# A mixture-of-experts and attention kernel: the last chunk's projections are reordered, the row split and the placement sort are moved forward

## The chip, the cores and the metric

The kernel runs on one core of a Trainium2 chip, in one launch. The metric is the device time of one execution in microseconds (us). A core has five engines that run their own instruction streams and meet at semaphores: TensorE (PE, matrix products into the eight PSUM banks), VectorE (DVE), ScalarE (ACT), GpSimd (POOL) and SyncE (SP, which here only issues DMAs). DMAs are issued by the queues of SP, ACT and POOL.

## What is computed

Two blocks over 2048 tokens of width 256. Each normalises x, computes an attention-like part s and a gate g, and returns x + s * g.

```
# block 0: linear attention with cumulative sums; ternary gate (not touched by the change)
# block 1
xn = layernorm(x)
q, k, v = split(xn @ qkv_w.T + qkv_b)            # 16 heads of 16
scores = q k / 4 + slope[h] * (k_pos - q_pos), causal softmax, @ v, @ out_w.T + out_b
logits = xn @ gate_w.T + gate_b                  # 8 experts
top_vals, top_idx = top_k(logits, 2); routing = softmax(top_vals)
out = sum over experts e of weight_e * ((glu(xn @ w1[e].T + b1[e])) @ w2[e].T + b2[e])
x = x + s * silu(out)
```

## The kernel before

Tokens stand in 16 tiles of 128 (NT), in four chunks of 512 (NC = 4, TC = 4 tiles a chunk). The work of block 1 has two stages that matter here.

The projection stage is the loop over the chunks on TensorE (L1348 to L1377), ACT (L730 to L752), DVE (L1052 to L1061) and SP (L394 to L403). Of every chunk TensorE first projects queries and keys (24 products, four banks m = 0 to 3), transposes the next chunk, and then projects values and expert logits of the four tiles (one product with the bias row, L1374, and six of `pairs`, L1272, for each tile). Queries and keys are split into three bfloat16 parts: ACT writes part 0, TensorE subtracts it from the bank (`take_part`), ACT writes part 1, and so on, 12 `part` activations a chunk. ACT also copies the values and logits out (`values`, L721 and L722). `high` and `low` split the transposed rows into two float16 halves, XTH and XTL, the tile XT. SP writes the parts to HBM (L399) and loads them back, spread over the rows of OPS (`first_load` for heads 0 and 1, chunk by chunk; `load(2)` and `load(3)` for the next two heads).

DVE ranks each token's logits (`rank`, five operations a chunk) and then runs `sort`, a chain of 28 small operations, each of which waits for the one before. Three counts along the chain matter: MARKED = 3 (the chosen experts are marked, TensorE can count them in `count_tokens`), PLACED = 21 (every token has its row in the expert buffer, SLOT), SORTED = 28.

Once PLACED, POOL scatters the tokens' rows, each as two float16 halves of 256, to their two places in HBM (`scatter`, two indirect DMAs a tile, 32 in all, L575). The rows come from XR, a view of XT that is written after all projections have read XT: ACT writes the high halves (L772, eight operations), POOL subtracts for the low halves (L566, eight operations).

The attention stage is one long software-pipelined loop of STEPS = 684 steps n on every engine (L1516 on TensorE). For every tile, `score_a` computes scores, and DVE takes row maxima of them (`reduce_a`, L1174). From step LEAD = 44 on, `score_b` computes the transposed scores of the tile 44 steps back, ACT takes the exponential (L806), and `values` multiplies with v (L1470). `score_b` of a chunk needs the finished row maxima as three rows of its operand. These go from DVE (`row_maxima`) over POOL (`maxima(m)`, five small operations, L548 to L556) and TensorE (`turn_maxima(m)`, L1478) to ACT (`max_rows`, `rows_out`). TensorE runs its steps in order. It waits for `maxima(0)` at step 12, for `maxima(1)` at step 28, for `maxima(2)` at step 52 and for `maxima(3)` at step 84, for these are the steps n of `TURN_AT`, five after the last tile of a chunk. Expert blocks run inside the same loop from step 92.

POOL works in program order too. In the kernel before its order is: subtractions, `maxima(0)`, then, once PLACED, scatters of tiles 0 to 3, `maxima(1)`, tiles 4 to 9, `maxima(2)`, tiles 10 to 15, `maxima(3)`.

DVE interleaves the last chunk's ranks and the sort with `reduce_a`, two operations of the chain a step (L1222).

Of the kernel before, what the change touches and what calls it, by code (L numbers as in the profile page):

```python
# [18 lines left out]
P = 128  # L19
# [86 lines left out]
def build(nc, x, w_qkv0, w_out0, w_ffn, b_ffn, w_qkv1, b_qk1, b_v1, w_out1, b_out1, slopes, pos_rows, pick,  # L106
          masks, ident, sel, table, gate_w, gate_b, w1, b1, w2, b2, out):
    ctx = ExitStack()
    with ctx:
# [92 lines left out]
        xt16 = XT[:, :, :, :].rearrange("p a k s -> p (a k s)")  # L202
        XR = xt16.rearrange("p (t a d) -> p t a d", t=NT, a=2)
        xt32 = xt16.bitcast(F32)
# [121 lines left out]
        def _(sp):  # L326
# [81 lines left out]
            for m in range(4):  # L408
                sp.wait_ge(parts_out[m], 16 * NC)
            load(2)  # L410
            load(3)
# [49 lines left out]
        def _(pool):  # L461
# [101 lines left out]
            head_values(1)  # L563
            for r in range(NT // 2):
                pool.wait_ge(xr_high, r + 1)
                pool.tensor_tensor(XR[:, 2 * r:2 * r + 2, 1, :], XN[:, 2 * r:2 * r + 2, :],  # L566
                                   XR[:, 2 * r:2 * r + 2, 0, :], ALU.subtract).then_inc(xr_low, 1)
            head_values(2)
            head_values(3)

            def scatter(tiles):

                for t in tiles:
                    for a in range(2):
                        pool.indirect_dma_start(  # L575
                            out=x_rows, out_offset=bass.IndirectOffsetOnAxis(ap=SLOT[:, a, t:t + 1], axis=0),
                            in_=XR[:, t, :, :].rearrange("p a d -> p (a d)"), in_offset=None).then_inc(x_scattered, 16)

# [11 lines left out]

            maxima(0)
            pool.wait_ge(sorting, PLACED)
            pool.wait_ge(xr_low, NT // 2)
            pool.wait_ge(rows_zero, 16 * (SLOTS * BLOCKS // P // 2))
            scatter(range(0, 4))
            maxima(1)
            scatter(range(4, 10))
            maxima(2)
            scatter(range(10, NT))
            maxima(3)  # L600

# [26 lines left out]
        def _(act):  # L628
# [95 lines left out]
            def part(m, j):  # L724

                scale = 1 / WS if m >= 2 else HD ** -0.5 / WS
                return act.activation(QP[m][:, j, :], PS[2 + m][:, :], ACT.Identity, scale=scale, bias=BQK[:, m:m + 1])

            act.wait_ge(gsplit, 1)
            for c in range(NC):  # L730
                for m in range(4):
                    act.wait_ge(qk_ps, 4 * c + m + 1)
                    wait(act, parts_out[m], 16 * c)
                    if c == 0 and m == 0:
                        act.wait_ge(rows_kept[0], 32)
# [12 lines left out]
                values(c, (0, 1))  # L748
# [3 lines left out]
                values(c, (2, 3))  # L752
            def gate_tanh(b, f):
# [15 lines left out]

            act.wait_ge(v_ps, NT)  # L770
            for r in range(NT // 2):
                act.activation(XR[:, 2 * r:2 * r + 2, 0, :], XN[:, 2 * r:2 * r + 2, :], ACT.Copy).then_inc(xr_high, 1)  # L772
            act.wait_ge(sorting, GAP)
# [68 lines left out]
        def _(dve):  # L842
# [184 lines left out]
            def rank(c, k):  # L1027
# [21 lines left out]
                ins.then_inc(ranked, 1)  # L1049

            norm_apply(1, NC)
            for c in range(NC):  # L1052
# [4 lines left out]
                if c == 0:  # L1057
                    scale_biases()
                if c:
                    for k in range(5):  # L1060
                        rank(c - 1, k)  # L1061


            def glu(b, f):
# [144 lines left out]
            def end_product(n):  # L1209
# [4 lines left out]
                                         ALU.mult).then_inc(fin_b, 1)  # L1214

            for n in range(STEPS):
                if n < TOTAL:
                    reduce_a(n)
                    ended = ends_of(n)
                    if ended is not None:  # L1220
                        row_maxima(ended)
                for k in (2 * n, 2 * n + 1):  # L1222
                    if k < 5:
                        rank(NC - 1, k)
                    elif k < 5 + SORTED:
                        sort(k - 5)
                for f in range(2):
# [26 lines left out]
        def _(pe):  # L1254
# [86 lines left out]
            def take_part(m, j):  # L1341

                return mm(PS[2 + m][:, :], MASK[:, 4 + m // 2, :], QP[m][:, j, :], start=False, stop=True, skip_group_check=True)

            pe.wait_ge(wq1l, 2)
            pe.wait_ge(cast_in, 32)
            pe.wait_ge(relus, 4 * NC)
            for c in range(NC):  # L1348
                pe.wait_ge(xth, KK * (NC + c) + KK)
                pe.wait_ge(xtl, KK * (NC + c) + KK)  # L1350
                for m in range(4):
                    wait(pe, qk_p2, 4 * c - 3 + m)
# [9 lines left out]
                cols = slice(2 * D, 3 * D + E)  # L1362
                for t in range(TC):
                    tile = TC * c + t
                    bank = PS[6 + tile % 2][:, 0:D + E]
                    if tile == 0:
                        pe.wait_ge(gate_mid, 2 * NC)
                    if tile >= 2:
                        pe.wait_ge(lg_copied, tile - 1)
                    if t == 2:  # L1370
                        for m in range(4):
                            pe.wait_ge(qk_p1, 4 * c + m + 1)
                            take_part(m, 1).then_inc(qk_s2, 1)
                    mm(bank, ONE1[0:1, 1, :], BROW[0:1, 2 * D:], start=True, stop=False)  # L1374
                    pairs(bank, [lambda k: WQH[:, k, cols], lambda k: WQL[:, k, cols]], x_tile(c, t), False,
                          first=False).then_inc(v_ps, 1)

# [21 lines left out]

            def count_tokens():  # L1400

                pe.wait_ge(sorting, MARKED)
                pe.wait_ge(gate_mid, 2 * NC)
                pe.wait_ge(lg_copied, NT)
                marks = HOT[:, :, :].rearrange("p e t -> p (e t)")
                mm(PS[6][:, 0:P], MASK[:, 3, :], marks, start=True, stop=True)
                mm(PS[6][:, P:2 * P], ONEB[:, 0:P], marks, start=True, stop=True).then_inc(count_ps, 1)

            pe.wait_ge(qk_p2, 4 * NC)
            pe.wait_ge(lg_copied, NT)  # L1410

# [104 lines left out]
            for n in range(STEPS):  # L1516
                if n < TOTAL:
                    score_a(n)
                if n == 6:
                    count_tokens()  # L1520
                if n == LEAD:
# [106 lines left out]
```

## Time and profile before

| | us |
|---|---|
| median of three runs | 920.29 |
| lowest and highest | 918.25 and 923.57 |
| the profiled execution, device time | 922.75 |
| its span, first to last instruction | 920.9 |

The span is 1.85 us shorter than the device time of the same execution. Busy shares of the span:

| engine | busy us | share |
|---|---|---|
| PE | 797.2 | 87% |
| DVE | 610.9 | 66% |
| ACT | 477.0 | 52% |
| POOL | 225.5 | 24% |

A busy share is a mean over the whole program. The change touches the stretch from about 174 to 261 us, so the rows of that stretch are the ones to read, engine by engine. A row of the timeline gives the start, the duration (of a merged group, where "x" counts its instructions), engine, line, operation, operands, and in brackets how long the engine had been idle and which instruction ended the wait. The granted clock (PEclk) is 1.00 at 2.4 GHz and 0.50 at 1.2 GHz.

### The profile page before, as it was taken

How to read it: one execution, taken by the hardware profiler on the slowest of the kernel's cores; microseconds unless marked ns; L12 is line 12 of the kernel's file. 1: busy time of each engine (PE TensorE's matmuls, PEld its weight loads, DVE VectorE, ACT ScalarE, POOL GpSimd, SP SyncE). 2: the span in 40 equal slices, each digit the busy share in tenths (PEclk: the TensorE clock that was granted, in tenths of full speed). 3: DMA queues.
4: the chain of work that ended last, by engine and by line, in shares of the span. 5: the costliest groups of instructions: out<-in, count | busy, mean ns of one | idle time of the engine just before them, and what ended most of it. 6: DMA issues, size and time to landing. Idle time of an engine off the chain costs nothing.

```text
span 920.9 us, 13676 instructions
## 1 busy us (share of the span) xinstructions
PE 797.2 (87%) x4894; PEld 383.7 (42%) x4894; DVE 610.9 (66%) x1176; ACT 477.0 (52%) x991; POOL 225.5 (24%) x337
## 2 busy tenths in 40 slices
PE   3465856995699999999999999999999998989986
PEld 1243433442133454445444544544444453333443
DVE  5999998226876666667667667666766766974211
ACT  2355313754056656655565565556555655646540
POOL 2747875205670000000000000000000004730111
PEclk9788877887599999999999999999999999979995
DMA  9703121333433252235335322523632222330011
GB/s 299 255 1 103 57 93 46 115 116 109 137 134 110 64 118 88 65 90 114 92 88 119 98 65 85 116 78 91 117 113 64 82 73 59 99 132 1 23 35 34
DMA packets 78003, 86.97 MB, mean 94 GB/s; under 512 B 34293, under 2 KB 61416, under 8 KB 77544
## 3 DMA queue, kind: packets, MB, share of 16 engines
q1 hardware_dynamic: 72120, 74.83, 28.1%
q0 software_dynamic: 3328, 9.38, 3.3%
q10 hardware_dynamic: 2488, 1.89, 0.7%
q8 instruction: 39, 0.64, 0.3%
q14 instruction: 28, 0.23, 0.1%
HBM read 40.34 MB, written 28.31 MB: 75 GB/s over the span
## 4 chain that ended last, share of the span: by engine, by line
PE 63%; DVE 16%; issue 8%; POOL 6%; ACT 5%; ACTq 1%; DMA 1%; POOLq 0%; DVEq 0%
PE bank L1470 14%; PE bank L1448 10%; PE bank L1428 10%; PE bank L1386 7%; PE bank L1396 5%; PE bank L1485 3%; PE bank L1272 3%; DVE PR L956 3%; POOL XT L586 3%; POOL x_rows L575 2%; ACT PR L806 2%; PE bank L1315 2%; PE bank L1511 2%; DVE PM L1174 2%; DVE ACC L860 2%
## 5 line engine op out<-in xcount | busy, mean ns | idle before, releaser
L1174 DVE TENSOR_REDUCE PM<-bank 128x1 f32<-128x512 f32 (+3 forms) x640 | 364.7, 604 | 178.1 <-PE bank L1431 141.9
L806 ACT ACTIVATE PR<-bank 128x512 f32<-128x512 f32 (+3 forms) x640 | 328.2, 534 | 275.8 <-PE bank L1448 154.3
L1428 PE MATMUL bank<-OPS 108*128 108x512 bf16 (+3 forms) x640 | 231.7, 367 | 11.9 <-DVE PM L1174 11.2
L1448 PE MATMUL bank<-OPS 111*128 111x512 bf16 (+3 forms) x640 | 225.6, 356 | 12.3 <-ACT PR L806 9.1
L1470 PE MATMUL bank<-PR,VS 128*17 128x512 f32 (+3 forms) x1280 | 156.0, 539 | 2.0 <-ACT PR L806 0.4
L548 POOL TENSOR_TENSOR NP<-NM,NIL 128x8 bf16<-128x8 f32 x32 | 7.7, 241 | 484.7 <-DVE NM L1182 484.6
L1428 PEld LDWEIGHTS bank<-OPS 108*128 108x128 bf16 x640 | 64.7, 101 | 98.5 <-DVE PM L1174 75.4
L1448 PEld LDWEIGHTS bank<-OPS 111*128 111x128 bf16 x640 | 62.7, 98 | 88.7 <-ACT PR L806 67.3
L1386 PE MATMUL bank<-WB 128*128 128x256 f16 x552 | 91.0, 273 | 1.0
L1386 PEld LDWEIGHTS bank<-WB 128*128 128x128 f16 x552 | 47.8, 100 | 42.2 <-issue 21.2
L1431 PE MATMUL bank<-MASK 128*128 128x128 bf16 x256 | 58.0, 227 | 0.0
L1315 PE MATMUL bank<-VV,YT 128*128 128x256 f32 x64 | 24.0, 556 | 38.2 <-DVE YT L960 38.2
L1451 PE MATMUL bank<-MASK 128*128 128x128 bf16 x256 | 56.7, 222 | 0.0
L1396 PE MATMUL bank<-WB,YT 128*128 128x256 f32 x184 | 45.9, 392 | 0.0
L1272 PE MATMUL bank<-XT,VV 128*128 128x512 f16 x144 | 34.6, 403 | 12.4 <-issue 10.9
L1485 PEld LDWEIGHTS bank<-SEL,U 128*128 128x128 f32 x256 | 31.8, 195 | 25.0 <-issue 22.5
L1396 PEld LDWEIGHTS bank<-WB,YT 128*128 128x128 f32 x184 | 33.1, 189 | 20.5 <-issue 11.8
L1470 PEld LDWEIGHTS bank<-PR,VS 128*17 128x17 f32 x1280 | 21.3, 95 | 47.1 <-issue 19.9
L1315 PEld LDWEIGHTS bank<-VV,YT 128*128 128x128 f32 x64 | 18.4, 296 | 43.2 <-issue 39.1
L1485 PE MATMUL bank<-SEL,U 128*128 128x34 f32 x256 | 35.4, 284 | 0.8 <-ACT U L795 0.8
L575 POOL DMA_INDIRECT x_rows<-XT,SLOT x32 | 31.0, 969 | 13.2 <-issue 9.1
L586 POOL DMA_INDIRECT XT<-y_rows,SLOT x32 | 31.2, 975 | 10.0 <-issue 8.5
(172 smaller groups left out, 911.6 us busy)
## 6 DMA issues: line engine op xcount, KB each, us to landing
WB<-W SPq DMA_DIRECT2D x23, 512.0 KB, 3.6
x_rows<-PR SPq DMA_DIRECT2D x23, 256.0 KB, 3.9
WB<-in_w SPq DMA_DIRECT2D x23, 256.0 KB, 3.5
y_rows<-XT SPq DMA_DIRECT2D x23, 256.0 KB, 2.8
OPS<-qk_parts SPq DMA_DIRECT2D x28, 192.0 KB
OPS<-qk_parts SPq DMA_DIRECT2D x28, 128.0 KB
W<-in_w SPq DMA_DIRECT2D x6, 512.0 KB, 6.1
qk_parts<-WB SPq DMA_DIRECT2D x8, 384.0 KB, 3.4
```

The source lines that it names most:

```text
L586: pool.indirect_dma_start(out=GB[:, n % GATHERS, a, :], out_offset=None, in_=y_rows, in_offset=bass.IndirectOffsetOnAxis(ap=SLOT[:, a, t:t ...
L806: act.activation(PR[:, tile % RING, off:CH], PS[2 + tile % 2][:, off:CH], ACT.Exp).then_inc(b_exped, 1)
L1174: dve.tensor_reduce(PM[:, c % 2, j, xq, gg:gg + 1], bank[:, 0:width], AX.X, ALU.max).then_inc(a_reduced, 1)
L1272: done = mm(out, w if weight_first else d, d if weight_first else w, start=first and k == 0 and j == 0, stop=last and k == KK - 1 and j == 2)
L1315: last = mm(PS[6 + r][:, D * q:D * q + D], OT0[:, k, P * (2 * r + q):P * (2 * r + q) + P], WO0[:, k, :], start=k == 0, stop=k == KK - 1)
L1386: last = mm(PS[5][:, SLOTS * part:SLOTS * part + SLOTS], W1B[b % 2][:, wp, col:col + P], XB[b % 2][:, dp, k, :], start=j == 0, stop=j == 5)
L1396: last = mm(PS[7][:, D * q:D * q + D], YT[:, b % 2, f, P * q:P * q + P], W2B[b % 2][:, f, :], start=f == 0, stop=f == KK - 1)
L1428: last = mm(bank[:, 0:width], OPS[0:ROWS_A, h % 4, 0, P * (TC * a + xq):P * (TC * a + xq) + P], OPS[0:ROWS_A, h % 4, 1, CH * gg:CH * gg + ...
L1431: last = mm(bank[:, P * xq:P * xq + P], MASK[:, 0, :], MASK[:, 2, :], start=False, stop=True)
L1448: last = mm(bank[:, off:CH], OPS[0:ROWS_B, h % 4, 1, P * k:P * k + P], OPS[0:ROWS_B, h % 4, 0, CH * b + off:CH * b + CH], start=True, stop ...
L1470: last = mm(PS[4][32 * n:32 * n + HD + 1, off:CH], VS[:, (2 * p + j) % 4, k, :], PR[:, (first + n) % RING, off:CH], start=b > 0 and k0 == ...
L1485: last = mm(PS[7][:, wide * q:wide * q + wide], U[:, m % 2, P * q:P * q + P], SEL[:, :], start=True, stop=True)
```

## The change

It does the following, with nothing else altered:

- In the last chunk (c = 3), TensorE and ACT do values and logits of all four tiles first, then queries and keys. `count_tokens` follows directly on the last query and key products, ahead of the last chunk's `take_part` calls, and no longer stands at step 6 of the loop.
- The float16 rows are made chunk by chunk, in XT's own columns of that chunk. `rows_high(c - 1)` (two ACT operations) stands behind part 0 of chunk c, for the last chunk behind all parts. `rows_low` moves from POOL to DVE (two operations a chunk): chunks 0 and 1 in the projection loop, chunks 2 and 3 behind PLACED.
- DVE does the last chunk's ranks and `sort` up to PLACED before the loop, then `rows_low(2)` and `rows_low(3)`, then `sort` up to EXPERTS_KNOWN = 24, and the last four inside the loop from step 4.
- POOL: no subtractions; scatters of tiles 0 to 3, `maxima(0)`, tiles 4 to 8, `maxima(1)`, tiles 9 to 15, `maxima(2)`, `maxima(3)`. A scatter waits for its own rows only.
- SP waits for all 32 scatters before `load(2)` and `load(3)`.

```diff
@@ SP
                 sp.wait_ge(parts_out[m], 16 * NC)
+            sp.wait_ge(x_scattered, 16 * 2 * NT)
             load(2)
             load(3)
@@ POOL
-            for r in range(NT // 2):
-                pool.wait_ge(xr_high, r + 1)
-                pool.tensor_tensor(XR[:, 2 * r:2 * r + 2, 1, :], XN[:, 2 * r:2 * r + 2, :],
-                                   XR[:, 2 * r:2 * r + 2, 0, :], ALU.subtract).then_inc(xr_low, 1)
 ...
                 for t in tiles:
+                    pool.wait_ge(xr_low, t // 2 + 1)
 ...
-            maxima(0)
             pool.wait_ge(sorting, PLACED)
-            pool.wait_ge(xr_low, NT // 2)
             pool.wait_ge(rows_zero, 16 * (SLOTS * BLOCKS // P // 2))
             scatter(range(0, 4))
+            maxima(0)
+            scatter(range(4, 9))
             maxima(1)
-            scatter(range(4, 10))
+            scatter(range(9, NT))
             maxima(2)
-            scatter(range(10, NT))
             maxima(3)
@@ ACT
+            def rows_high(c):
+
+                act.wait_ge(v_ps, TC * c + TC)
+                for r in range(2):
+                    act.activation(XT[:, r, :, CH * c:CH * c + D], XN[:, TC * c + 2 * r:TC * c + 2 * r + 2, :],
+                                   ACT.Copy).then_inc(xr_high, 1)
             for c in range(NC):
+                if c == NC - 1:
+                    values(c, range(TC))
 ...
                 if c + 1 < NC:
                     high(c + 1, KK * NC)
+                if c:
+                    rows_high(c - 1)
 ...
+            rows_high(NC - 1)
@@ DVE
+            def rows_low(c):
+
+                for r in range(2):
+                    dve.wait_ge(xr_high, 2 * c + r + 1)
+                    dve.tensor_tensor(XT[:, r, :, CH * c + D:CH * c + 2 * D], XN[:, TC * c + 2 * r:TC * c + 2 * r + 2, :],
+                                      XT[:, r, :, CH * c:CH * c + D], ALU.subtract).then_inc(xr_low, 1)
 ...
+            for k in range(PLACED):
+                sort(k)
+            rows_low(NC - 2)
+            rows_low(NC - 1)
+            for k in range(PLACED, EXPERTS_KNOWN):
+                sort(k)
             for n in range(STEPS):
 ...
-                for k in (2 * n, 2 * n + 1):
-                    if k < 5:
-                        rank(NC - 1, k)
-                    elif k < 5 + SORTED:
-                        sort(k - 5)
+                if EXPERTS_KNOWN <= n + EXPERTS_KNOWN - 4 < SORTED:
+                    sort(n + EXPERTS_KNOWN - 4)
@@ PE
+                if c == NC - 1:
+                    project_values(c, range(TC))
                 for m in range(4):
                     wait(pe, qk_p2, 4 * c - 3 + m)
 ...
                 if c + 1 < NC:
                     transposes(c + 1, NC)
+                else:
+                    count_tokens()
```

## Rows read from the trace of the kernel before

**Rows 1.** Page, part 2: 40 slices of the span, busy tenths and granted clock.
```profile
PE   3465856995699999999999999999999998989986
PEclk9788877887599999999999999999999999979995
```

**Rows 2.** Chain that ended last, 255 to 262 us: start, duration, what.
```profile
258.43 0.96 POOL x_rows L575
...
260.89 0.22 PE bank L1478
```

**Rows 3.** Timeline of PE around the attention loop's `turn_maxima` calls.
```profile
244.49 0.27 PE L1478 MATMUL bank<-MASK,NP 128*24 128x128 bf16 x1 [3.34 <-POOL NP L556]
...
252.92 0.58 PE L1448 MATMUL bank<-OPS 111*128 111x512 bf16 x1
...
260.89 0.22 PE L1478 MATMUL bank<-MASK,NP 128*24 128x128 bf16 x1 [0.68 <-POOL NP L556]
...
814.97 0.27 PE L1478 MATMUL bank<-MASK,NP 128*24 128x128 bf16 x1 [2.75 <-POOL NP L556]
```

**Rows 4.** Timeline of POOL, 215 to 246 us.
```profile
215.35 9.87 POOL L566 TENSOR_TENSOR XT<-ACC,XT 128x512 f16<-128x512 f32 x8
...
232.95 1.15 POOL L575 DMA_INDIRECT x_rows<-XT,SLOT  x1 [4.07 <-DVE SLOT L1149]
...
242.03 0.96 POOL L575 DMA_INDIRECT x_rows<-XT,SLOT  x1 [0.30 <-issue]
244.49 0.99 POOL L575 DMA_INDIRECT x_rows<-XT,SLOT  x1 [0.15 <-issue]
```

**Rows 5.** Timeline of PE in the projections, 179 to 212 us.
```profile
179.08 0.84 PE L1343 MATMUL bank<-WB,MASK 128*128 128x512 bf16 x2 [1.73 <-ACT LG L722]
...
201.11 5.34 PE L1272 MATMUL bank<-XT,WB 128*128 128x512 f16 x24
...
211.26 0.71 PE L1374 MATMUL bank<-BROW,ONE 1*128 1x264 f32 x2
211.90 0.85 PE L1272 MATMUL bank<-WB,XT 128*128 128x264 f16 x6
```

**Rows 6.** Timeline of ACT, 176 to 219 us.
```profile
176.64 2.04 ACT L688 ACTIVATE W<-PR 128x1024 f16<-128x1024 f32 x2
...
214.54 4.25 ACT L772 ACTIVATE XT<-ACC 128x512 f16<-128x512 f32 x8
```

**Rows 7.** Timeline of DVE: ranks with POOL idle, then beside POOL's subtractions, then the sort.
```profile
195.89 0.42 DVE L1042 TENSOR_TENSOR U<-LG 128x256 f32<-128x256 f32 x1
...
215.72 1.26 DVE L1042 TENSOR_TENSOR U<-LG 128x256 f32<-128x256 f32 x1
...
226.27 0.42 DVE L1127 TENSOR_TENSOR_SCAN U<-PR,bank 128x128 f32<-128x128 f32 x1
...
232.47 0.18 DVE L1149 CAST SLOT<-U 128x32 int32<-128x32 f32 x1
...
245.22 8.55 DVE L1174 TENSOR_REDUCE PM<-bank 128x1 f32<-128x256 f32 x16 [2.75 <-PE bank L1431]
```

**Rows 8.** Windows, PE alone: window, its length, busy (instructions), granted clock, DMA share, GB/s.
```profile
179.00:180.00 1.00, 0.92 (x3) 0.66 0.00 0
...
189.00:190.00 1.00, 1.00 (x4) 0.72 0.13 39
...
257.00:258.00 1.00, 1.00 (x7) 0.59 0.50 184
...
814.00:815.00 1.00, 0.03 (x1) 0.60 0.54 152
...
824.00:825.00 1.00, 1.00 (x11) 0.78 0.00 0
```

**Rows 9.** Timeline of SP's queue.
```profile
278.26 0.76 SPq L425 DMA_DIRECT2D WB<-W  x1
...
324.40 4.29 SPq L372 DMA_DIRECT2D OPS<-qk_parts  x6
```

More of the change, by code:

```diff
@@ L202, in build @@
         xt16 = XT[:, :, :, :].rearrange("p a k s -> p (a k s)")
-        XR = xt16.rearrange("p (t a d) -> p t a d", t=NT, a=2)
         xt32 = xt16.bitcast(F32)
@@ L576, in scatter @@
                             out=x_rows, out_offset=bass.IndirectOffsetOnAxis(ap=SLOT[:, a, t:t + 1], axis=0),
-                            in_=XR[:, t, :, :].rearrange("p a d -> p (a d)"), in_offset=None).then_inc(x_scattered, 16)
+                            in_=XT[:, t % TC // 2, t % 2, CH * (t // TC):CH * (t // TC) + CH], in_offset=None).then_inc(x_scattered, 16)
             def gather(first, last):
@@ L747, in _ @@
                     high_parts(E // 2 - 1)
-                values(c, (0, 1))
+                if c + 1 < NC:
+                    values(c, (0, 1))
                 for m in range(4):
@@ L751, in _ @@
                     part(m, 2).then_inc(qk_p2, 1)
-                values(c, (2, 3))
+                if c + 1 < NC:
+                    values(c, (2, 3))
+            rows_high(NC - 1)
             def gate_tanh(b, f):
@@ L768, in gate_linear @@
                                bias=BB[:, b % 2, 0, f:f + 1]).then_inc(gate_read, 1)
-            act.wait_ge(v_ps, NT)
-            for r in range(NT // 2):
-                act.activation(XR[:, 2 * r:2 * r + 2, 0, :], XN[:, 2 * r:2 * r + 2, :], ACT.Copy).then_inc(xr_high, 1)
             act.wait_ge(sorting, GAP)
@@ L1058, in _ @@
                     scale_biases()
+                elif c + 1 < NC:
+                    rows_low(c - 1)
                 if c:
@@ L1061, in _ @@
                         rank(c - 1, k)
+            for k in range(5):
+                rank(NC - 1, k)
             def glu(b, f):
@@ L1343, in take_part, with project_values, count_tokens @@
                 return mm(PS[2 + m][:, :], MASK[:, 4 + m // 2, :], QP[m][:, j, :], start=False, stop=True, skip_group_check=True)
+            def project_values(c, tiles):
+                cols = slice(2 * D, 3 * D + E)
+                for t in tiles:
+                    tile = TC * c + t
+                    bank = PS[6 + tile % 2][:, 0:D + E]
+                    if tile == 0:
+                        pe.wait_ge(gate_mid, 2 * NC)
+                    if tile >= 2:
+                        pe.wait_ge(lg_copied, tile - 1)
+                    mm(bank, ONE1[0:1, 1, :], BROW[0:1, 2 * D:], start=True, stop=False)
+                    pairs(bank, [lambda k: WQH[:, k, cols], lambda k: WQL[:, k, cols]], x_tile(c, t), False,
+                          first=False).then_inc(v_ps, 1)
+            def count_tokens():
+                pe.wait_ge(sorting, MARKED)
+                pe.wait_ge(gate_mid, 2 * NC)
+                pe.wait_ge(lg_copied, NT)
+                marks = HOT[:, :, :].rearrange("p e t -> p (e t)")
+                mm(PS[6][:, 0:P], MASK[:, 3, :], marks, start=True, stop=True)
+                mm(PS[6][:, P:2 * P], ONEB[:, 0:P], marks, start=True, stop=True).then_inc(count_ps, 1)
             pe.wait_ge(wq1l, 2)
@@ L1360, in _ @@
                     take_part(m, 0).then_inc(qk_s1, 1)
[L1362 to L1376, printed above, removed]
+                if c + 1 < NC:
+                    project_values(c, (0, 1))
+                for m in range(4):
+                    pe.wait_ge(qk_p1, 4 * c + m + 1)
+                    take_part(m, 1).then_inc(qk_s2, 1)
+                if c + 1 < NC:
+                    project_values(c, (2, 3))
             def up(b, f, part, j):
@@ L1398, in down @@
                 last.then_inc(ye_ps, 1)
[L1400 to L1407, printed above, removed]
             pe.wait_ge(qk_p2, 4 * NC)
-            pe.wait_ge(lg_copied, NT)
             def score_a(tile):
@@ L1518, in _ @@
                     score_a(n)
-                if n == 6:
-                    count_tokens()
                 if n == LEAD:
```

## The prediction

> **What bounds the kernel now.** I read the page's slices first: TensorE is busy to nine tenths or more from the twelfth slice on, except in slices 10 and 11, and there its clock is at half speed [rows 1]. So once the attention loop runs at its pace, nothing but TensorE's own work counts, and what a change of the stage before is worth is read from the moment at which TensorE passes a fixed point of the loop. The chain of waits gives that point. It runs along POOL's scatters to 259.39, over `maxima(2)`, and enters TensorE at 260.89, at step 52, and stays with TensorE's stream afterwards [rows 2]. The timeline of TensorE shows the two waits: 3.34 us at step 28, until 244.49, and 0.68 us at step 52, until 260.89. Between them lie 260.89 - 0.68 - 244.49 = 15.7 us of steps 28 to 52 with hardly a hole [rows 3]. I take the time at which step 52's turn runs as the measure. Its shift is the shift of the end, as long as nothing later waits.
>
> **What sets 260.89.** POOL's timeline: the first scatter starts at 232.95, released by SLOT, and the eighth at 242.03. A scatter is thus 0.96 us and 0.30 us to the next, 1.265 us; `maxima(1)` and the turn take from 242.99 to 244.49 on TensorE, 1.5 us [rows 3, 4]. Call the first scatter's start S. Eight scatters end at S + 10.0, the turn of step 28 comes at S + 11.5, twelve more scatters and `maxima(2)` give S + 27.9 = 260.9, as measured.
>
> **In the changed order** the same prices give: scatters of tiles 0 to 3 end at S' + 10.0; `maxima(0)`, 1.5, S' + 11.5; ten scatters for tiles 4 to 8, 12.4, S' + 23.9; `maxima(1)` and the turn of step 28 at S' + 25.4; fourteen scatters, 17.6; `maxima(2)` and the turn of step 52 at S' + 44.5. All of the sort's gain goes into S', and 16.6 us of it are given back, since 32 scatters instead of 20 now stand ahead of step 52. The balance is (S' + 44.5) - (S + 27.9) = S' - 216.4.
>
> **S', step by step.** First the ACT operations inserted in the chunks. `rows_high` is 2 x 0.53 = 1.06 us (4.25 us for eight [rows 6]). In chunk 1 ACT is late already: TensorE waits 1.73 us for the logits' copy behind the weight copies of 2.04 us [rows 5, 6]. The 1.06 us delays that copy, but `take_part` 1 no longer stands behind it (four products, about 1.6 us at the slow clock, which came after 179.08). Net about -0.5 us. In chunk 2 `rows_high(1)` delays the copy that tile 10 and then tile 12 wait for, by about 1 us. So the last chunk's first value product starts at about 201.6, where the query and key products started at 201.11 [rows 5]. Four tiles at 1.42 us (a bias product, six products of 0.85 us that overlap a little [rows 5]) end at 207.3, and the last logits are copied by 207.8. Before, they came after the queries and keys and the parts.
>
> Five ranks: 0.42 us each with POOL idle, but 1.26 us beside POOL's subtractions [rows 7]. These are gone (9.87 us on POOL, [rows 4]), so I take 0.42 plus 0.04 between two, 2.3 us, to 210.1. Sort 0 to 7 are eight such small operations: between 2.4 us, by the durations without POOL, and 5 us, as measured beside it. I take 2.8, the near end, to 212.9. `count_tokens` comes on TensorE after the query and key products (5.34 us [rows 5]), 207.3 + 5.3 = 212.6, and is done at 213.1. So the two meet, and the count is what sort 8 waits for. Sort 8 to 20, thirteen operations, are 3.55 us of duration between 226.27 and 232.65, where maxima stood between them [rows 7]; alone and each waiting for the one before, some 4.0 us, to 217.0. With 0.3 us to the first scatter, S' = 217.3. It is 15.6 us earlier than 232.95. The balance at step 52 is 217.3 - 216.4 = +0.9 us.
>
> **What else moves, and its cover.** Queries and keys of the last chunk end later: without values between them the chain of 12 ACT parts of about 0.6 us and `rows_high(2)` runs from 208.7 to 218.9, so the loop's first score is at about 219 instead of 214.7. DVE has `rows_low(2)` and `rows_low(3)` to do, 4 x 0.7 us, the last of them waiting for `rows_high(3)` (two more ACT operations), and behind them in its order three sort operations and `reduce_a`: it starts on maxima at about 221.7. Who waits for that is `maxima(0)`, not needed before S' + 10 = 227.3, and step 28. Maxima cost 0.53 us each (8.55 us for 16 [rows 7]); with the wait of step 12 until S' + 11.5 = 228.8, DVE and TensorE are at step 28 at about 236.5, and POOL lets them on at S' + 25.4 = 242.7. So 6 us of cover; without it each us here would cost one. The turn of step 28 is 1.8 us earlier than 244.49, TensorE is at step 52 at 242.7 + 15.7 = 258.4, and waits there until 261.8: 3.4 us instead of 0.7.
>
> POOL's `head_values` stand earlier and ahead of S'. Removing the subtractions from POOL costs nothing and gains only what DVE's operations gain. The moved loads: SP holds `load(2)` and `load(3)` until the last scatter has landed. Before, the last was issued at S + 41.9 and SP went on at 278.26 [rows 9]; by the same 3.4 us after its start the last scatter of the new order (S' + 42) lets SP go on at 262.7. Two loads are about 2 x 4.8 us of issue (six parts of one took 4.29 us [rows 9]), until 272.3, landed by 276 to 278. Heads 2 and 3 are needed at step 80, which TensorE passed some 22.5 us after step 52, now about 284. Cover 6 us. The first expert block's fetch stands behind them in SP's queue, at 272.3, and was at 278.26: earlier. Both at nothing.
>
> **The clock.** The trace shows the same wait once more: at 812.2 TensorE stood 2.75 us for `maxima` behind POOL's gathers, until 814.97 [rows 3]. The clock fell within that wait and came back only in the window at 824 [rows 8]. After the wait of 1.73 us at 179.08 it fell to half as well, until 189.6 [rows 5, 8]. Before the change the wait of step 52 (0.68 us) leaves the clock at full speed, which it had reached at 257.6 [rows 3, 8]. A wait of 3.4 us there will probably let it fall. Price: about 7.5 to 9 us at half speed after the wait, in a stretch where TensorE had nine tenths of its time filled, so 3.0 to 4.7 us lost; lower bound zero, if it does not fall. I take 3.6, as the nearest row is that of 814.97.
>
> **Sum.** +0.9 + 3.6 = +4.5 us. On the profiled execution's own 922.75 us that is 927.3; this execution lay 2.5 us above the median of the runs, and on the median it is 920.3 + 4.5 = 924.8 us.
>
> **Rivals.**
> (1) The clock holds through the wait of step 52. Against it are the rows of 179.08 and 814.97; for it, that part of the wait's length depends on S' alone. Time 920.3 + 0.9 = 921.2.
> (2) The clock does not fall at 179.7, since in the new order TensorE has four `take_part` products in that gap. The last two value tiles of chunk 1 and the query and key products of chunk 2 then run at full speed. That is up to 4 us off S'; the parts' DMAs, for which ACT waits next, take back perhaps 1. S' is then about 214.3, and with the fall at step 52 the sum is -2.1 + 3.6 = +1.5, 921.8; without it 918.2.
> (3) Slower: DVE's `rows_low` operations, two SBUF operands each, run just as POOL writes the first scatters, and hold them back, as POOL's subtractions and DVE's ranks held each other (0.42 against 1.26 us [rows 7]). It decides if a scatter cannot proceed beside such an operation; then four of 0.7 us go onto POOL's chain: 924.8 + 2.8 = 927.6. Against it: DVE did sort operations of two SBUF operands beside the first scatters in the kernel before, with the scatters still 1.265 us apart [rows 4]. The Trainium skill (SBUF — State Buffer, section Who interferes with whom) says that a VectorE instruction with two SBUF inputs contends with a GpSimd instruction that reads SBUF, and infers that descriptor generation is spared by it; by its first half this rival would be the forecast, and the scatter rows bear out the second.
> (4) Faster: POOL's chain does not bind. If a scatter's 1.265 us had been lengthened by the loads that ran beside it, and were 1.15 or less without them, the turn of step 52 would be ready by 258.4 and TensorE's own path would decide: 258.4 - 260.9 = -2.5 us, no stall, no fall, 917.8. Against it: the distance was the same for all scatters, whatever the DMAs did.
>
> **How the numbers follow.** The forecast has 0.55, its own range 922.5 to 927 (S' by 1 us either way, the clock 3.0 to 4.7). Rival 1 has 0.17, rival 2 0.15, rival 3 0.07, rival 4 0.06. The single runs of before spread over 5.3 us, about as much as one such stretch of slow clock more or less, so that a measurement tells 0.5% or 4.6 us from no change, hardly less. Range 918.8 to 928: it leaves out part of rivals 2 and 4 and the upper edge of rival 3. The forecast's 4.5 us lies on the border of 0.5%: not quite half of it and rival 3 make slower 0.37; half of rival 4 and the clock-holding part of rival 2 make faster 0.09; the rest, 0.54, is within 0.5%.
>
> **What would show it.** First scatter at 216 to 219; turn of step 28 at about 243; turn of step 52 within 1 us of 262, with a wait of about 3 us released by POOL's maxima; a half-speed stretch of 7 to 10 us behind it; no wait at step 80; SP's `load(2)` at about 263. Wrong if TensorE's wait at step 52 is under 1 us, if scatters are not 1.265 us apart, or if S' is off by more than 2 us.

## The result

| | us |
|---|---|
| kernel before, median of 22 runs (lowest, highest) | 920.64 (913.28, 923.97) |
| changed kernel, median of 22 runs (lowest, highest) | 924.94 (922.82, 928.65) |
| ratio, with 95% interval | 1.0054 (1.0035 to 1.0072) |
| profiled execution of the changed kernel, device time and span | 922.57 and 920.8 |

The change costs 0.54%, 4 to 5 us, close to the forecast. The profile shows that it does so in another way than the prediction held likely. S' stands, as in the prediction, for the start of the first scatter in the kernel at hand.

The profiled execution of the changed kernel, 922.57 us, lies just below the lowest of its 22 runs, and that of the kernel before lay above its median, so the two spans are equal, 920.8 and 920.9. Read apart, they still show where the time moved. A timeline row gives start, duration, engine, line, operation, and in brackets the idle time before it and what ended it. This is POOL in the changed kernel, to be held against [rows 4]:

```profile
210.12 1.31 POOL L572 DMA_INDIRECT x_rows<-XT,SLOT  x1 [7.50 <-DVE SLOT L1168]
...
219.74 0.96 POOL L572 DMA_INDIRECT x_rows<-XT,SLOT  x1 [0.30 <-issue]
...
222.20 0.99 POOL L572 DMA_INDIRECT x_rows<-XT,SLOT  x1 [0.15 <-issue]
...
233.61 0.96 POOL L572 DMA_INDIRECT x_rows<-XT,SLOT  x1 [0.30 <-issue]
...
236.08 0.98 POOL L572 DMA_INDIRECT x_rows<-XT,SLOT  x1 [0.15 <-issue]
...
252.54 0.96 POOL L572 DMA_INDIRECT x_rows<-XT,SLOT  x1 [0.30 <-issue]
```

The scatters start at 210.12, 22.8 us earlier than in the profile of the kernel before, and from the fourth on keep their distance of 1.265 us. Not all of the 22.8 us are the change's doing: 2.3 us lie ahead of the stretch that it touches, and some 5 us are TensorE's clock in that stretch, which differed between the two executions (more on this behind the experiments). The last starts at S' + 42.4. TensorE's timeline shows what became of it, against [rows 3] and [rows 5]; L1508 is `turn_maxima`, L1458 `score_a`, L1294 the query and key products, L1377 the bias product of a value tile:

```profile
177.79 0.71 PE L1377 MATMUL bank<-BROW,ONE 1*128 1x264 f32 x2 [1.84 <-ACT LG L718]
...
180.53 5.34 PE L1294 MATMUL bank<-XT,WB 128*128 128x512 f16 x24
...
194.41 0.68 PE L1377 MATMUL bank<-BROW,ONE 1*128 1x264 f32 x2 [0.18 <-ACT LG L718]
...
199.96 5.34 PE L1294 MATMUL bank<-XT,WB 128*128 128x512 f16 x24
...
222.10 0.28 PE L1508 MATMUL bank<-MASK,NP 128*24 128x128 bf16 x1 [2.71 <-POOL NP L556]
...
236.07 0.27 PE L1508 MATMUL bank<-MASK,NP 128*24 128x128 bf16 x1 [6.13 <-POOL NP L556]
...
255.00 0.22 PE L1508 MATMUL bank<-MASK,NP 128*24 128x128 bf16 x1 [3.14 <-POOL NP L556]
...
282.43 0.29 PE L1458 MATMUL bank<-OPS 108*128 108x128 bf16 x1 [4.18 <-DMA OPS<-qk_parts]
```

Steps 12, 28 and 52 wait for POOL's maxima, as predicted: 2.71, 6.13 and 3.14 us, and step 52 passes at S' + 44.9. It passes at 255.00, 5.9 us earlier than before. Most of the lead goes at step 80: TensorE stands 4.18 us, until 282.43, for a load of OPS. No wait for a load stood at that place in the kernel before, whose steps 80 and 84 (`turn_maxima` of chunk 3) are these:

```profile
283.61 0.22 PE L1428 MATMUL bank<-OPS 108*128 108x128 bf16 x1
...
287.24 0.23 PE L1478 MATMUL bank<-MASK,NP 128*24 128x128 bf16 x1
```

The changed kernel passes step 84 at 287.81. Against the kernel before it is 5.9 us ahead at step 52, loses 0.5 us up to step 80 and 4.2 us in the wait there, and another 1.8 us up to step 84, since the clock fell to its lower level in that wait (at 280.2) and was back at 287.1. So 5.9 us are lost with the wait at step 80 and behind it. The chain of waits runs through it (start, duration, what):

```profile
252.54 2.40 DMA x_rows<-XT,SLOT
255.02 0.31 SPq L362
...
262.94 2.58 SPq L371
265.56 16.82 DMA OPS<-qk_parts
282.43 0.29 PE bank L1458
```

SP goes on when the last scatter has landed and issues the two loads from 255.02 to 267.67. The last of their transfers lands 27.4 us after the first issue.

### The profile page after: what moved, and what is told of

Read it like the earlier page. It is cut to its first block, busy times and chain, and to the rows that moved or that the text cites. A ratio compares the mean times of both kernels' runs of the same rounds, so it can differ in the third digit from the quotient of the medians.

```text
span 920.8 us, 13671 instructions
## 1 busy us (share of the span) xinstructions
PE 792.5 (86%) x4894; PEld 383.0 (42%) x4894; DVE 612.6 (67%) x1184; ACT 476.7 (52%) x991; POOL 219.0 (24%) x329
## 4 chain that ended last, share of the span: by engine, by line
PE 59%; DVE 14%; issue 8%; POOL 7%; ACT 7%; DMA 3%; SPq 1%; ACTq 1%; POOLq 0%; DVEq 0%
PE bank L1500 13%; PE bank L1478 10%; PE bank L1458 9%; PE bank L1426 7%; PE bank L1436 5%; PE bank L1515 3%; POOL x_rows L572 3%; DVE PR L963 3%; POOL XT L583 3%; PE bank L1294 3%; ACT PR L813 2%; PE bank L1541 2%; DMA OPS<-qk_parts 2%; ACT U L802 1%; PE bank L1337 1%
## 5 line engine op out<-in xcount | busy, mean ns | idle before, releaser
L1458 PE MATMUL bank<-OPS 108*128 108x512 bf16 (+3 forms) x640 | 229.7, 364 | 11.7 <-DVE PM L1193 5.3
L1458 PEld LDWEIGHTS bank<-OPS 108*128 108x128 bf16 x640 | 64.7, 101 | 95.1 <-DVE PM L1193 65.8
L1294 PE MATMUL bank<-XT,VV 128*128 128x512 f16 x144 | 36.9, 421 | 13.3 <-DVE XT L875 12.4
```

Of the source, the lines that this page charges most:

```text
L1294: done = mm(out, w if weight_first else d, d if weight_first else w, start=first and k == 0 and j == 0, stop=last and k == KK - 1 and j == 2)
L1458: last = mm(bank[:, 0:width], OPS[0:ROWS_A, h % 4, 0, P * (TC * a + xq):P * (TC * a + xq) + P], OPS[0:ROWS_A, h % 4, 1, CH * gg:CH * gg + ...
```

## The experiments

Theory A, after this profile: the two moved loads need some 27 us from first issue to last landing, and hold step 80. Since both step 52 and the loads hang on the last scatters, they do so whatever S' is. Rivals: the wait at step 52 is the whole loss, as predicted (B); or the loads themselves are short and what stands behind them in the queue slows them (C).

**The loads beside the scatters again.**

```diff
-            sp.wait_ge(x_scattered, 16 * 2 * NT)
             load(2)
             load(3)
```

> The changed kernel without SP's wait for the scatters: load(2) and load(3) are issued beside the scatters again, as in the kernel before; all else of the change stays. Theory A (the moved loads hold TensorE 4.2 us at step 80, and the clock falls in that wait): the wait at step 80 is gone, the loads start near 236 and have landed well before step 80, the time falls by 4 to 6 us against the changed kernel, to 919 to 921. Rival B (the prediction's: the wait of step 52 behind 32 scatters is the whole loss, and the loads are covered): the wait at step 80 moves elsewhere and the time stays within 1.5 us of the changed kernel, 924 to 926. Both expect the wait of step 52 to stay at about 3 us.

Measured 919.25 us (916.73 to 922.21); ratio to the kernel before 0.9988 (0.9959 to 1.0017), no difference. Against the changed kernel's 1.0054 the line of SP is worth about 6 us. That is the size of what the profiles show behind it, the wait at step 80 with the slow clock after it (5.9 us above, 6.8 us in the repeat below). SP and TensorE in this kernel:

```profile
241.77 12.87 SPq L371 DMA_DIRECT2D OPS<-qk_parts  x6
```
```profile
256.63 0.22 PE L1507 MATMUL bank<-MASK,NP 128*24 128x128 bf16 x1 [3.35 <-POOL NP L555]
```

The wait at step 80 is gone, the wait at step 52 stands at 3.35 us, and the first scatter was at 211.77, so step 52 is again at S' + 44.9. B falls as the whole account.

**That line alone, in the kernel before.**

```diff
+            sp.wait_ge(x_scattered, 16 * 2 * NT)
             load(2)
             load(3)
```

> The kernel before with one line of the change alone: SP waits for the last scatter ahead of load(2) and load(3). The last scatter lands at about 278; step 80 was passed at 283.1. Theory A (two loads take some 27 us from the first issue to the last landing, since each transfer runs on few DMA engines): TensorE waits at step 80 until about 305, 22 us, and the time rises by 21 to 25 us, to 942 to 946. Rival C (a pair of loads lands in 13 to 15 us, as the prediction took it, and the wait in the changed kernel is due to the expert blocks' transfers behind them): waits until about 292, 9 us, 929 to 932.

Measured 945.08 us (943.65 to 945.85), ratio 1.027 (1.0223 to 1.0316), in the range of A. SP's first issue and TensorE's step 80:

```profile
278.89 0.31 SPq L363 DMA_DIRECT2D OPS<-position_rows  x1
```
```profile
306.01 0.29 PE L1429 MATMUL bank<-OPS 108*128 108x128 bf16 x1 [20.65 <-DMA OPS<-qk_parts]
```

27.1 us between them, about as in the changed kernel. This is the price of a pair of loads issued behind the scatters. The kernel before hid the pair in 46 us: it issued it from 237.6 on and needed it at 283.6. The issues of its second load there, without SP's wait:

```profile
242.25 12.16 SPq L372 DMA_DIRECT2D OPS<-qk_parts  x6
```

Beside the scatters a pair takes longer than 27 us (33.8 us in a later experiment, which moves the ONEB rows), so the kernel before had less to spare than 46 - 27 = 19 us; when its pair landed, its trace does not show.

**Why a pair takes 27 us: the same bytes in transfers of 16 rows.** (Changed kernel, SP's wait kept; the count that TensorE waits for changed accordingly.)

```diff
-                        rows = HD * parts_of * times_of
-                        src = parts[side, first:first + parts_of, HD * h:HD * h + HD, :]
-                        if times_of > 1:
-                            src = src.broadcast_to([times_of, HD, S])
-                        sp.dma_start(OPS[row:row + rows, h % 4, side, :], src).then_inc(...)
-                        row += rows
+                        for part in list(range(first, first + parts_of)) * times_of:
+                            src = parts[side, part, HD * h:HD * h + HD, :]
+                            sp.dma_start(OPS[row:row + HD, h % 4, side, :], src).then_inc(...)
+                            row += HD
```

> The changed kernel with SP's wait kept; every load's six transfers are cut into twelve of 16 rows each, the same bytes to the same rows (13 issues a head instead of 7). Theory A (transfers whose outer dimension is 3 or 2 run on few DMA engines, and one engine's queue sets the landing): each transfer spreads over 16 engines, the pair of loads lands within 3 us of its last issue, 17 to 20 us after SP goes on, before step 80, the wait of 4.2 us is gone, and the time is 919 to 921 as in e1_no_load_wait. Rival C (bytes or the expert blocks behind set the landing): the wait stays at 4 us or grows, since the issues take longer, and the time is 924 to 928.

Measured 917.9 us (914.46 to 922.53; 919 to 921 was expected), ratio 0.999 (0.996 to 1.0021): the wait at step 80 is gone though SP still waits for the scatters. SP's queue shows the twelve transfers a head:

```profile
258.81 5.78 SPq L369 DMA_DIRECT2D OPS<-qk_parts  x12
...
265.08 5.42 SPq L369 DMA_DIRECT2D OPS<-qk_parts  x12
```

The windows of the two kernels tell the difference (window, its length, PE busy, granted clock, share of the 16 DMA engines, GB/s). First the changed kernel, near the end of its loads; then this one, after its last issue at 270.5:

```profile
275.00:276.00 1.00, 1.00 (x7) 1.00 0.13 53
...
280.00:281.00 1.00, 0.00 (x0) 0.62 0.13 53
281.00:282.00 1.00, 0.00 (x0) 0.50 0.13 49
```
```profile
271.00:272.00 1.00, 1.00 (x12) 1.00 0.23 66
272.00:273.00 1.00, 0.97 (x6) 1.00 0.05 16
```

A share of 0.13 is the work of two of sixteen engines, at 53 GB/s together, for microseconds on end: the loads end on such a tail. Cut into 16-row transfers they are done within 2.5 us of the last issue, 14.5 us after the first. The Trainium skill (DMA: Bandwidth & Descriptors, section Why a DMA increments its semaphore by 16 and not by 1) says that a transfer is divided over the largest number of engines, up to 16, that divides the slowest dimension on both sides, and on SP's kind of queue over the lowest-numbered ones. With outer dimensions of 3 and 2 that is three and two engines, always the same. The windows agree with it in the share (0.19 from 267 to 268, 0.13 from 275 on); they do not show which engines were busy. C falls with this run: the expert blocks' transfers stand behind the loads here too, and the wait is gone. In all three executions in which the pair took about 27 us these transfers ran beside its tail, so what it would take with nothing behind it is not shown.

**POOL's chain ahead of step 52.** (The first experiment's edit, and this.)

```diff
             maxima(0)
-            scatter(range(4, 9))
+            scatter(range(4, 8))
             maxima(1)
-            scatter(range(9, NT))
+            scatter(range(8, 12))
             maxima(2)
+            scatter(range(12, NT))
             maxima(3)
```

> As e1_no_load_wait, and POOL scatters four tiles between two maxima (4, 4, 4, 4) instead of 4, 5, 7, 0. With S' the first scatter: turn of step 28 at S' + 23.2 (eight scatters fewer than two), turn of step 52 ready at S' + 34.8, while TensorE gets there by its own work at S' + 23.2 + 15.7 = S' + 38.9. If POOL's chain ahead of step 52 is what costs (S' + 44.9 in the changed kernel), step 52 comes 6 us earlier than in e1_no_load_wait and without a wait: 913 to 916. If scatters were free to be moved (TensorE's own path deciding anyway), no difference to e1_no_load_wait.

Measured 912.33 us (911.36 to 914.34), ratio 0.9912 (0.9881 to 0.9942), faster than both kernels. With the first scatter at 213.99:

```profile
237.40 0.27 PE L1508 MATMUL bank<-MASK,NP 128*24 128x128 bf16 x1 [3.59 <-POOL NP L555]
...
253.13 0.23 PE L1508 MATMUL bank<-MASK,NP 128*24 128x128 bf16 x1
```

Step 52 comes at S' + 39.1 without a wait, 15.7 us after step 28, the path the prediction had worked out for TensorE alone. Against the first experiment step 52 is 5.7 us nearer to S' and the median 6.9 us lower.

**The same division in the kernel before.** Its scatters after `maxima(1)` as 4 and 8 tiles instead of 6 and 6.

> The kernel before with its scatters divided as 4, 4, 8 tiles instead of 4, 6, 6. By the model of the prediction step 52's maxima are ready at S + 23.2 and TensorE gets there at S + 27.2 on its own, against S + 27.9 before: 0.7 us gained, no measurable difference to the kernel before. If the place of the scatters alone were what makes e2_split_4444 fast, the time would fall by several us, to 912 to 916.

Measured 920.83 us (913.02 to 922.73), ratio 1.0002 (0.9976 to 1.0029): nothing, as expected. The place of the scatters is worth something only once they start early. Its profiled execution, at the low end (913.02), shows something else:

```profile
168.82 1.04 PE L1262 MATMUL bank<-IDN,ACC 128*128 128x128 f32 x8
...
175.28 0.61 PE L1343 MATMUL bank<-WB,MASK 128*128 128x512 bf16 x2 [1.73 <-ACT LG L722]
...
179.00 5.34 PE L1272 MATMUL bank<-XT,WB 128*128 128x512 f16 x24
...
251.83 0.23 PE L1478 MATMUL bank<-MASK,NP 128*24 128x128 bf16 x1
```

Here the kernel before had the same 1.73 us wait as in [rows 5] and the clock stayed at its upper level: 5.34 us for chunk 2's query and key products, and step 52 at 251.83 instead of 260.89. The first of these rows is chunk 1's transposes, ahead of that wait. In the first profile of the kernel before they stand at

```profile
172.61 1.04 PE L1262 MATMUL bank<-IDN,ACC 128*128 128x128 f32 x8
```

Of the 9.1 us between the two executions 3.8 are thus there already, and 4.9 come in with the clock by the start of the last chunk (192.46 against 201.11). The code is the same up to there. Executions of one kernel thus differ by several us, and a position in one profile is best read from the transposes on, at the same level of the clock.

**The reorder of the last chunk undone, in the kernel with 4, 4, 4, 4.**

```diff
-                if c == NC - 1:
-                    project_values(c, range(TC))
 ...
-                if c + 1 < NC:
-                    project_values(c, (2, 3))
+                project_values(c, (2, 3))
+            count_tokens()
```

(The same on ACT.)

> e2_split_4444 with the last chunk's order undone on TensorE and ACT: queries and keys first, values and logits of two tiles each between the parts, the token count after the last value tile. Ranks and sort stay ahead of the loop on DVE, the row split stays moved. If the first scatter S' is set by when the last logits are out, it moves from 214.0 to about 222 (before, 13 us lay between the start of the queries and keys and the last value product), step 28 to 245.8, step 52 to 261.5, and the time is 8 us above e2_split_4444, 919 to 922: the reorder then carries the whole gain of e2_split_4444 over the kernel before. If the gain comes from taking the subtractions off POOL and the sort out of the loop, the time stays within 3 us of e2_split_4444, at most 915.5.

Measured 919.76 us (915.43 to 924.6), ratio 1.0001 (0.9973 to 1.003), 7.4 us above the kernel with the reorder. So with this division the earlier logits carry the whole gain over the kernel before. Sorting ahead of the loop and freeing POOL of the subtractions bring nothing in the time without them.

They do bring the scatters forward. The first scatter came at 217.73, not at 222, in an execution with the clock up all along: 46.8 us behind chunk 1's transposes, against 39.8 with the reorder (the changed kernel's first profile) and 55.5 in the kernel before with the clock up (the experiment above). But step 28 waits for the maxima behind sixteen indirect DMAs here, for eight in the kernel before, and comes at S' + 23.4 instead of S' + 11.5. That takes back more than the 8.7 us.

**A better division, and two waits behind it.** Scatters of 3, 3, 5 and 5 tiles; then with the loads cut as above as well; then with SP's four ONEB issues ahead of the last chunk's parts.

> e2_split_4444 with scatters of 3, 3, 5 and 5 tiles between the maxima. Turn of step 12 ready at S' + 9.1 (chunk 0's maxima are done at S' + 7.9), of step 28 at S' + 18.3 instead of S' + 23.4, of step 52 at S' + 32.4, where TensorE arrives at S' + 34 by its own work. Expected 5 us below e2_split_4444, 906 to 909, if POOL's chain ahead of step 28 binds there. The loads of heads 2 and 3 land at S' + 54 or so, step 80 is at S' + 56.5: no wait. If DVE's maxima bind instead of POOL, at most 2 us are gained, 910 to 912.

> e9_split_3355 with the loads cut into twelve transfers of 16 rows as in e4_spread_loads. If the loads of heads 2 and 3 are in time in e9_split_3355 (S' + 54 against step 80 at S' + 56.5), no difference to it, 906 to 909. If they are late there by their two narrow transfers' tail, this one is the faster by that wait, 1 to 4 us. Slower by 1 to 3 us if the 13 issues a head instead of 7 delay the expert blocks' fetches on SP's queue.

> e9_split_3355 with SP's four ONEB issues (3.04 us of its queue) moved from behind the last first_load to ahead of the last chunk's parts, where SP waits. In e9_split_3355 TensorE waits 1.95 us at step 44 for these rows and 1.29 us at step 24 for the second last first_load. The wait at step 44 should go, that of step 24 stay: 1.5 to 2 us below e9_split_3355, 906.5 to 908.5, if nothing else is late next; the same as e9_split_3355 if TensorE then waits for POOL's maxima at step 52.

Measured 909.07, 909.49 and 907.86 us; ratios 0.9886 (0.9848 to 0.9924), 0.9892 (0.9853 to 0.9931) and 0.9865 (0.9829 to 0.9901). By its median the first gained 3.3 of the expected 5 us over the division 4, 4, 4, 4; its interval overlaps that of 0.9912, so the gain is not shown clear of noise. Two DMAs come late next in its TensorE timeline:

```profile
229.97 0.66 PE L1458 MATMUL bank<-OPS 108*128 108x512 bf16 x3 [1.29 <-DMA OPS<-qk_parts]
...
242.68 0.58 PE L1478 MATMUL bank<-OPS 111*128 111x512 bf16 x1 [1.95 <-DMA OPS<-ONEB]
```

The cut loads change nothing there, since step 80 is not late. The ONEB rows moved forward took their wait away; the 1.2 us of median are within the spread of six runs. In that last kernel step 80 waits again, and so shows when the pair of loads landed that SP issued beside the scatters, its first issue and step 80:

```profile
233.44 0.31 SPq L362 DMA_DIRECT2D OPS<-position_rows  x1
```
```profile
267.28 0.23 PE L1459 MATMUL bank<-OPS 108*128 108x128 bf16 x1 [0.50 <-DMA OPS<-qk_parts]
```

That is 33.8 us, more than the 27 us behind the scatters.

**The changed kernel once more,** unaltered, beside the last one.

> The changed kernel once more, unaltered, on the chip of this group, to see how the first scatter S' and the wait at step 80 stand to each other in another execution. If the loads set the end, the wait at step 80 is 4 us again whatever S' is, since both it and step 52 hang on the last scatter: step 52 at S' + 44.9, step 80 at S' + 72. Time 923 to 927.

Measured 925.1 us (922.24 to 929.52), ratio 1.004 (1.0015 to 1.0065). Its profiled execution (926.36) lies nearer the median than the first. POOL, TensorE, and a window of the second wait:

```profile
214.65 1.31 POOL L572 DMA_INDIRECT x_rows<-XT,SLOT  x1 [7.50 <-DVE SLOT L1168]
```
```profile
183.52 6.90 PE L1294 MATMUL bank<-XT,WB 128*128 128x512 f16 x24
...
259.51 0.22 PE L1508 MATMUL bank<-MASK,NP 128*24 128x128 bf16 x1 [2.71 <-POOL NP L556]
...
287.17 0.29 PE L1458 MATMUL bank<-OPS 108*128 108x128 bf16 x1 [4.77 <-DMA OPS<-qk_parts]
```
```profile
285.00:286.00 1.00, 0.00 (x0) 0.83 0.14 55
...
292.00:293.00 1.00, 1.00 (x7) 0.76 1.24 288
```

As expected: step 52 at S' + 44.9, step 80 at S' + 72.5 (in the first profile S' + 72.3), whatever S' is. The clock did not fall in the wait of 2.71 us at step 52. It fell in the longer one, at 285.7, and stayed at its lower level until 292.5.

## Why the number was right and its account was not

**What bounds the kernel, and the shape of the chain: right.** POOL's chain sets step 52, at S' + 44.9 in four executions (this one, the first and the third experiment, and the repeat), where S' + 44.5 was worked out, and TensorE's own path there is 15.7 us. The waits at steps 12, 28 and 52 came within 0.6 us of where they were put (S' + 12.0, 26.0 and 44.9 against 11.5, 25.4 and 44.5). That the scatters moved ahead of step 52 give back what S' gains is what the division 4, 4, 4, 4 bears out: step 52 at S' + 39.1 instead of S' + 44.9, and a time 6.9 us lower than the first experiment's.

**S': 217.3 predicted, 210.1 and 214.7 in the two profiles of the changed kernel.** The prediction was to be wrong if S' is off by more than 2 us, and it is. In part the executions differ ahead of the change: chunk 1's transposes begin at 170.29 and 173.16 in the two, and at 172.61 in the profile that the sum started from. For the rest chunk 2's query and key products took 5.34 and 6.90 us instead of the slow 7.2: the clock stayed up in one, and was down for a shorter time in the other. That is the outcome of rival 2, but not by its reason. Rival 2 had `take_part` products in TensorE's gap; they end at 175.95, ahead of it, and the gap is 1.84 us long with nothing in it, no shorter than the 1.73 us before. The clock stayed up around it in four of the nine profiled executions with the new order in chunk 1 (this one, the first experiment, the reorder undone, and the 16-row loads with 3, 3, 5, 5), and in one of three with the old one. No run shows that the order decides it.

Like held against like, the prediction was close. With the clock up in both, the first scatter comes 39.8 us after chunk 1's transposes in the changed kernel and 55.5 us in the kernel before: 15.7 us earlier, where 15.6 were forecast. Step 52 then comes at 84.7 against 55.5 + 27.9 = 83.4, 1.3 us later, an estimate from the two profiles, where +0.9 was forecast. The steps behind the last chunk's start were right too. In the first profile the last chunk's first value product began at 194.41, and from there to the first scatter are 15.7 us, as between 201.6 and 217.3 in the prediction. This is the profile's DVE:

```profile
200.65 0.64 DVE L1047 TENSOR_TENSOR U<-LG 128x256 f32<-128x256 f32 x1 [3.64 <-ACT LG L718]
...
203.90 0.39 DVE L1136 TENSOR_TENSOR HOT<-U 128x128 bf16<-128x128 f32 x1
...
205.83 0.42 DVE L1146 TENSOR_TENSOR_SCAN U<-PR,bank 128x128 f32<-128x128 f32 x1
...
209.63 0.18 DVE L1168 CAST SLOT<-U 128x32 int32<-128x32 f32 x1
```

The ranks took 2.7 us where 2.3 were counted (the first four were 0.50 to 0.64 us each, beside POOL's `head_values`, which end at 202.6), sort 0 to 7 took 2.4 us where 2.8 were counted, and sort 8 to 20 took 3.98 us where 4.0 were counted. The token count was done before sort 7 ended (205.4 against 205.8), so it was not what sort 8 waited for; the prediction had put the count last.

**The clock after step 52: mis-sized.** I took 3.6 us. In the first profile the clock fell and was back soon:

```profile
256.00:257.00 1.00, 1.00 (x10) 0.68 0.31 53
...
259.00:260.00 1.00, 1.00 (x4) 0.62 0.33 90
```

That is 3.4 us at the lower level instead of 7.5 to 9, and in the other profile it did not fall there at all. The cost can be read from the time between step 52 and the arrival at step 80: 22.7 us in the kernel before, 23.3 here, 23.2 in the first and 23.1 in the third experiment, 22.9 in the repeat. The term is 0 to 0.5 us, not 3.6. The two rows that the prediction went by have slow stretches of 9.5 us behind the wait (814.97) and of 10.2 us (179.3 to 189.5), so its own 7.5 to 9 was read too short; neither was near in length to what came.

**The loads: the step that failed.** "Two loads are about 2 x 4.8 us of issue [...], until 272.3, landed by 276 to 278. [...] Cover 6 us. [...] Both at nothing." The landing was put 4 to 6 us behind the end of issue. The issues took 12.7 us instead of 9.6, and the landing came 14.7 us behind their end: the pair took 27.4 us instead of 14, and there was no cover. In the second profile, which lies nearer the median, the account is: step 52 at 259.51, 1.4 us before the kernel before; 4.8 us of wait at step 80, which TensorE passes 3.6 us after the kernel before (287.17 against 283.6); and another 2.1 us by step 84, in the slow stretch up to 292.5:

```profile
292.87 0.23 PE L1508 MATMUL bank<-MASK,NP 128*24 128x128 bf16 x1
```

There it is 5.6 us behind the kernel before. The spans differ by 3.6 us only (924.5 against 920.9), since this execution went faster further on; 1.2 us of that lie between the late turn at 814.97 (here 821.07) and the next, where the clock was low for 10.2 us before and for 6.8 us here. So the loads cost the wait and the slow clock behind it, 5.9 and 6.8 us in the two profiles, where the prediction had nothing. It had +3.6 for a clock that cost 0.5 at most. That the sum was near the measured 4.3 us is luck. How much the clock in the projections, which differs from execution to execution, adds to the medians or takes off them stays open. The prediction's own test, "no wait at step 80", showed the step wrong. The page of the kernel before could have warned: its list of DMA issues gives no landing time for any of the OPS loads, and load(3)'s six issues there took 12.16 us, against 4.29 for later ones.

**The rivals.** Rival 1, that the clock holds through the wait of step 52, held in one of the four executions with that wait (the repeat). Rival 2's outcome came wholly in one of the two profiles and partly in the other, without its reason. Rival 3 shows, at a fifth of its price. The two scatters that started while `rows_low` ran took 1.31 and 1.34 us instead of 0.96, as here behind DVE's second pair:

```profile
213.03 1.34 POOL L572 DMA_INDIRECT x_rows<-XT,SLOT  x1 [0.30 <-DVE XT L1062]
```

The first scatter of the kernel before, 1.15 us [rows 4], had such an operation beside it too, for a shorter time:

```profile
233.03 0.35 DVE L1151 TENSOR_TENSOR U<-U,PR 128x192 f32<-128x192 f32 x1
```

So the scatters of the kernel before were not all 1.265 us apart: from the first to the second it was 1.46 us. The prediction's argument against this rival had overlooked it, and the rows do not bear out, as it said, that descriptor generation is spared by such operations: it is lengthened a little. The first eight scatters end at S' + 10.6 instead of 10.0, 0.5 us more, where 2.8 were priced. It is about the difference between S' + 44.5 and S' + 44.9. Rival 4 did not happen: the distance was the same beside the loads (first experiment) and without them. None of the rivals was the moved transfers: they had been given a cover and no chance of their own.

## What to carry to other kernels

When a transfer is moved, price it from first issue to last landing, not by its issues. If the profile gives no landing time, take the time for which the DMA share stays up after the last issue, and look for a share that stays at one or two engines out of sixteen: here it stood behind transfers whose outer dimension is 2 or 3. Before a sum is called right, hold each of its terms against its own row: here one term of 3.6 us that hardly came and one of nothing that cost 6 us nearly made up for each other. Work split over a shared queue (here POOL's scatters and maxima) should be divided by what each waiting step needs first. With the loads issued early, the change as a whole made no difference with one division of the scatters (ratio 0.9988) and 0.9% with another (0.9912).

## What was unexpected of the hardware

- In the changed kernel the last of the fourteen load transfers was issued by 267.7 and landed at 282.4, most of the last 7 us at 49 to 53 GB/s and a DMA share of 0.13. In the kernel before the loads ran beside the scatters, were issued by 254.4 and needed at 283.6, and nothing waited for this tail.
- The SP queue itself was held: the first expert block's transpose took 8.59 us to issue behind the loads, 1.39 us in the kernel before, and 1.38 us behind the 16-row transfers.
- A scatter that ran beside a DVE operation with two SBUF operands (192 to 512 elements a partition) took 1.15 to 1.35 us, all others 0.96 to 1.00 us, in all twelve profiles.
- In or within 4 us behind a wait of TensorE of 1.72 to 1.84 us the clock fell in seven of twelve profiled executions and stayed up in five. The same code did both: chunk 2's query and key products took 5.34, 7.21 and 7.37 us in the three executions with the old order. The kernel before ran between 913 and 925 us; how much of that is this clock is not shown.
